# Two transformer layers on one core: the second attention's products with the values start one unit sooner

### Which function is being tuned?

```python
q = _heads_to_batch(hidden @ Wq, 16)          # (batch * 16, 1024, 64)
k, v = split(hidden @ Wkv)                    # the same shapes
scores = einsum('bid,bjd->bij', q, k) * 64 ** -0.5
probs = softmax(scores, axis=2)
out = einsum('bij,bjd->bid', probs, v)
x = x + _batch_to_heads(out, 16) @ Wo + bo
```

### What was edited?

One table is altered. Its list number i says which products (k) TensorE makes in unit i of a step, behind the scores of unit i + 2. The second block of the step before has its products in the first half of the table, the first block of this step in the second half. Before, both stood in three units (4 to 6 and 12 to 14). Now the first begin in unit 3 and are spread over four units (3 to 6), and the second stand in units 11 to 13. Nothing else is altered: the same matmuls run, and the places of the projections (units 2, 4, 6, 9, 11, 15), of the spread (8 and 13), the division (0 and 9) and the mix (1 and 10) stay.

```diff
     PIECE_AT = [2, 4, 6, 11, 9, 15]
-    VALUES_AT = [[], [], [], [], [0, 1, 2], [3, 4, 5], [6, 7], [], [], [], [], [], [0, 1, 2], [3, 4, 5], [6, 7], []]
+    VALUES_AT = [[], [], [], [0, 1], [2, 3, 4], [5, 6], [7], [], [], [], [], [0, 1, 2], [3, 4, 5], [6, 7], [], []]
```

### What does the profiler show before the change?

The page is one execution under the profiler, slowest core; times in us unless marked ns, Lnnn a source line. Parts: engine busy times, 40 slices in busy tenths (PEclk is TensorE's granted clock), DMA queues, the critical chain, the costliest instruction groups (busy, mean ns, idle before and its releaser), DMA issues. The chain is left out here.

```text
span 1431.8 us, 20360 instructions
## 1 busy us (share of the span) xinstructions
PE 1273.7 (89%) x6408; PEld 770.4 (54%) x6408; DVE 1242.2 (87%) x2063; ACT 815.1 (57%) x1354; POOL 609.9 (43%) x729
## 2 busy tenths in 40 slices
PE   5989999987669999999999999999996489999998
PEld 3434444443445455454554554554542468888886
DVE  6878888753698999999999999999994779999998
ACT  2156666663465566666666665666652256666665
POOL 3312222111255677666766667676664011111110
PEclk9989999996789999999999999999998689999999
DMA  6701111000156667766676676677654067667672
GB/s 190 252 17 45 31 31 31 1 2 1 30 149 157 163 160 184 184 168 163 164 180 168 172 179 159 159 188 180 168 151 114 17 154 169 146 156 158 144 160 64
DMA packets 69802, 182.97 MB, mean 128 GB/s; under 512 B 17984, under 2 KB 27840, under 8 KB 65536
## 3 DMA queue, kind: packets, MB, share of 16 engines
q1 hardware_dynamic: 57264, 148.04, 41.5%
q0 software_dynamic: 12288, 33.57, 9.4%
q10 hardware_dynamic: 144, 0.07, 0.0%
HBM read 54.07 MB, written 9.96 MB: 45 GB/s over the span
## 5 line engine op out<-in xcount | busy, mean ns | idle before, releaser
L1059 ACT ACTIVATE a_probs<-a_scores,a_neg_max 128x1024 f32<-128x1024 f32 x256 | 285.1, 1114 | 189.4 <-DVE a_neg_max L960 186.7
L960 DVE TENSOR_REDUCE a_neg_max<-a_scores 128x1 f32<-128x1024 f32 x256 | 307.4, 1201 | 34.4 <-PE a_scores L886 33.5
L971 DVE STREAM_TRANSPOSE a_turned<-a_probs 128x1024 f32<-128x1024 f32 x256 | 315.0, 1230 | 1.7 <-ACT a_probs L1059 0.6
L1104 POOL COPY a_probsT<-a_turned 32x1024 f32<-32x1024 f32 x256 | 264.8, 1034 | 13.6
L899 PE MATMUL a_out_ps<-a_probsT,a_v 128*64 128x512 f32 x1024 | 244.8, 610 | 9.7 <-DMA a_probsT<-a_turned 9.2
L885 PE MATMUL a_scores<-a_k_hi,a_q 128*128 128x512 f32 x512 | 218.1, 426 | 23.4 <-ACT a_probs L1059 19.8
L587 ACT ACTIVATE a_probsT<-a_slots 128x1024 f32<-128x1024 f32 (+1 forms) x192 | 153.2, 810 | 112.3 <-PE a_slots L409 110.9
L886 PE MATMUL a_scores<-a_k_lo,a_q 128*128 128x512 f32 x512 | 203.1, 397 | 0.0
L1102 POOL DMA_DIRECT2D a_probsT<-a_turned x256 | 125.4, 496 | 144.6 <-issue 93.0
L1404 POOL TENSOR_TENSOR moe_w_lo<-moe_w,moe_w_hi 128x384 fp32r<-128x384 f32 x33 | 43.4, 1315 | 269.4 <-ACT moe_w_hi L1370 269.4
L885 PEld LDWEIGHTS a_scores<-a_k_hi,a_q 128*128 128x128 f32 x512 | 97.4, 190 | 92.6 <-issue 41.8
(11 more groups left out here) (196 smaller groups left out, 2275.5 us busy)
## 6 DMA issues: line engine op xcount, KB each, us to landing
a_probsT<-a_turned SPq DMA_DIRECT2D x512, 128.0 KB, 3.5
a_probsT<-a_turned POOLq DMA_DIRECT2D x256, 128.0 KB, 3.4
moe_comb<-comb_dram SPq DMA_DIRECT2D x64, 512.0 KB, 6.5
a_k_hi<-a_k_hi SPq DMA_DIRECT2D x64, 128.0 KB, 2.7
a_k_lo<-a_k_lo SPq DMA_DIRECT2D x64, 128.0 KB, 2.7
moe_w<-moe_w_dram SPq DMA_DIRECT2D x33, 192.0 KB, 4.9
a_q<-stacks_dram SPq DMA_DIRECT2D x32, 128.0 KB, 2.7
a_k<-stacks_dram SPq DMA_DIRECT2D x8, 512.0 KB, 4.1
```

The lines of the kernel that those rows point to most:

```text
L960: nc.vector.tensor_reduce(neg_max[:, i:i + 1], scores[:, u % plan.SLOTS, :], axis=AX.X, op=ALU.max, negate=True).then_inc(max_ready, 1)
L971: nc.vector.transpose(turned[:, m % plan.TURNED, :, :, t, :], probs[:, u % plan.PROBS, :].rearrange("p (k c i) -> p c k i", c=4, i=32)).th ...
L1059: nc.scalar.activation(probs[:, u % plan.PROBS, :], scores[:, u % plan.SLOTS, :], ACT.Exp, bias=neg_max[:, j:j + 1], accum_out=sums[:, n % ...
L1104: nc.gpsimd.tensor_copy(in_place(m, a, a), as_turned(m, a, a)).then_inc(band_kept, 1)
```

### How long did it take before?

| | before |
|---|---|
| median of 3 runs | 1431.18 us (1425.84 to 1437.59) |
| profiled execution | 1433.55 us, span 1431.8 us |
| TensorE matmul busy | 1273.7 us, 89% of the span |
| VectorE busy | 1242.2 us, 87% |
| ScalarE busy | 815.1 us, 57% |
| GpSimd busy | 609.9 us, 43% |
| from 500 to 900 us: TensorE, VectorE busy | 370.3 us, 383.3 us of 400 |

### What was predicted before the run?

VectorE was taken to bound the full attention. Delays of 1.2 and 1.9 us on TensorE came to 2.4 us a step, 38 us in 16 steps, less a little: 1466 us, between 1444 and 1478 us.

### What happened to the run time?

Run time went up by 4.4%.

The changed kernel took 1495.32 us (median of 4 runs, 1490.95 to 1496.97) against 1429.74 us before: a ratio of 1.044, 95% interval 1.0407 to 1.0473. It is 65.6 us slower, outside the range that was given, to 1478 us. The profiled executions differ by nearly as much: a span of 1494.8 us against 1431.8 us, and almost all of that lies in the full attention, where a step took 43.7 us before. Now eight of the fourteen distances between like projections are 47.1 to 47.3 us, five are 48.7 to 49.1 us and one is 48.0 us.

The account below looks back on a forecast made before the run.

Parts of the forecast that it names:

- what is waited for: Second half: TensorE would reach the three moved products at 730.2 us and wait for GpSimd's four copies, ending at 732.15 us.
- the idle time it replaces: TensorE's idle 0.77 us at 730.2 us in the kernel before, where it would come to the three moved products.
- what comes late first: Second half: projection 3, which ran at 730.95 us, and all behind it on TensorE would lose 1.2 us.
- the last two products now stand ahead of the scores of unit 16: Second half: 1.9 us of products delay already late scores; with 1.2 us more, their maximum moves from 740.97 to 744.1 us.
- the first half is neutral: First half of the table: no loss, since VectorE has no wait there and scores lie over a microsecond ahead.
- the sum of 2.4 us a step, 38 us in all: Second half: the maximum after the late one begins at 746.4 instead of 743.97 us, in each of 16 steps.
- a little: An unsized deduction from the 38 us, for steps where GpSimd's copies come sooner.

### Why the prediction had the direction and the place, and too small a sum

**The main cause.** The products of a step's first block now reach the head of TensorE's queue before the block's last quad is in its place. TensorE stands idle 2.31 us there in nearly every step, everything behind it comes late, and VectorE, the engine that bounds this stage, waits for scores and probabilities. When these products were made to read only a quad that had landed long before (same matmuls, same order, no wait for the last quad, whose probabilities the output then lacks), the kernel took 1447.8 us instead of 1495.3: the wait and what follows from it are 47.5 of the 65.6 us lost. What is left is about what the new order costs by itself (18 us, below). The second half of the table alone, which holds this early start, took 1493.8 us; the first half alone took 1431.9 us against 1430.9 before.

**Right: what is waited for, and that it costs more than the idle time it replaces.** The prediction held that the products would wait for the end of GpSimd's four copies. It took that end, 732.15 us, from one step of the trace of before and set TensorE's arrival 1.9 us ahead of it. After the change the copies end 0.97 us ahead of the maximum of unit 13 (715.05 against 716.02 us), where it was 0.95 us (732.15 against 733.10). The products start 0.36 us behind the end of the copies (715.41), not at it. The row of before for the maximum of unit 13:

```profile
733.10 1.18 DVE L960 TENSOR_REDUCE a_neg_max<-a_scores 128x1 f32<-128x1024 f32 x1
```

**Misread on the way: what comes late first.** The prediction let projection 3, and all behind it, lose 1.2 us. But the three products, 2.79 us, now stand ahead of that projection too. It starts 2.12 us behind the maximum of unit 13 (718.14 against 716.02 us), where it started 2.15 us ahead of it (730.95 against 733.10), so it lost 4.3 us. VectorE's first wait, 1.72 us, is therefore for the scores of unit 14, and not only for those of unit 16. For the units behind it most of this evens out, since the products no longer stand behind the scores of unit 14: the maximum of unit 17 begins 13.58 us behind that of unit 13 (729.60 us), where it was 10.87 us (743.97 us), so 2.7 us later, against 2.4 us forecast.

**Right: the last two products now stand ahead of the scores of unit 16.** With this alone, in the kernel before and with no quad waited for, the kernel took 1448.4 us, about 18 us more, with VectorE's waits grown from 1.64 to 2.75 us a step.

**Right alone, not in the full change: the first half is neutral.** The prediction said so because VectorE has no wait there and scores lie ahead. Alone it is. In the full change, though, that half shows 0.44 us in front of the subtraction of unit 6 and 0.26 us in front of a transpose of unit 9, and TensorE idles 1.13 us ahead of its products where it idled 0.33 us with this half changed alone. The wait for the last quad of the first block isn't the reason: without that wait TensorE still idled 0.9 to 1.2 us there in most steps. The traces suggest another: the second half's new order takes away VectorE's wait of 0.62 us between the last units, so the next half comes on sooner while the quad needs the same time to land. No run tried that by itself.

**Failed: the sum of 2.4 us a step, 38 us in all.** Three terms were put at nothing. The first is the 0.36 us from the end of the copies to the start of the products: with the second half alone a step in which the clock held took 46.41 us against 43.72, so 2.7 us. The second is the first half's waits: with both halves changed a step was 47.1 to 47.3 us, so about 3.5 us more than before. The third is the clock, below. The prediction also took "a little" off for steps where the copies come sooner; 15 of the 16 steps had the wait, at 2.31 to 2.48 us in all but the first, so there was nothing to take off.

**Failed: the clock was left out.** Behind the idle time TensorE's granted clock fell to 0.50 in some steps, and the same twelve matmuls took 4.24 to 4.49 us instead of 2.79. That was 6 of 15 rows in the profiled execution, and 12 of 15 with the second half alone. One row of each, in the first step, was 4.46 us long in the kernel before already, so the fall was there to be read; the new ones cost about 5 x 1.6 = 8 us and 11 x 1.65 = 18 us. The sum is then 16 x 3.5 + 5 x 1.6 = 64 us, against 65.6 measured. It also fits that both halves (1495.3 us) and the second alone (1493.8 us) cost about the same: the first half's 0.8 us a step goes with fewer falls of the clock. The Trainium skill, in "TensorE: Matmul & The Clock Gate", section "HAM oscillation — how this bites in real kernels", tells of matmuls that wait for transfers between bursts and begin the next burst at the lower clock. The traces agree in part: 1.00 before the wait, 0.50 behind it, and no lengthened row of three products where the wait was taken away; but in the kernel that the Trainium skill tells of every burst begins so, and here only 6 of 15 and 12 of 15 did. What decides in which steps the clock falls, at nearly the same idle time, stays open.

### What carries over to other kernels?

Before a consumer is moved forward on an engine that works in order, read from the trace when the last piece of its input is in place and when the engine would now arrive: here the products had stood 0.6 us behind that moment, and one unit sooner they stood 1.9 us ahead of it. Price such a wait by how far it delays the inputs of the engine that bounds the stage, and look at what the moved work now stands in front of. On TensorE add the possible fall of the clock behind the gap, and look for a row in the trace of before that shows one: here twelve matmuls took 4.46 us instead of 2.79 in the first step.

### What did the runs show of the hardware that was not expected?

Behind nearly the same idle time the granted clock fell from 1.00 to 0.50 in some steps and held in others. Leaving out the first step, the idle times in front of the three products were 2.31 to 2.48 us with both halves of the table changed, and the rows were lengthened in 5 of 14 steps; with the second half alone they were 2.31 to 2.66 us, and 11 of 14 were lengthened. The lower level lasted so long that twelve matmuls took 1.5 to 1.7 us more, and it was over before the projection behind them (0.50 us at 670.93 us, as at 718.14 us where the clock held).

The copies by DMA and GpSimd's own four copies finish a quad close together. With both halves changed, GpSimd's copies ended the wait in all fourteen steps behind the first; with the second half alone they ended it in nine, at 2.31 to 2.34 us of idle time, and a DMA in five, at 2.34 to 2.66 us. By this estimate, hastening one of the two ways alone would shorten the wait little. This was not tried.
